# Last batch of the long convolution: the third batch's residual through ScalarE and two accumulating transfers instead of VectorE

## The chip, the cores and the metric

One core of one Trainium2 chip runs the whole program. The metric is the device time of one execution in microseconds (us). Engines are named as in the profile: PE is TensorE, PEld its weight loads, DVE is VectorE, ACT is ScalarE, POOL is GpSimd, SP is SyncE; a "q" behind a name is that engine's queue or sequencer.

## What is computed

One decoder layer with a layer norm behind each of three parts, on `x` of shape (4, 1024, 256), all in float32:

```python
x = layernorm(x + hyena(x, ...))           # two long convolutions by FFT, gates, output projection w_out
x = layernorm(x + cross_attention(x, ctx)) # 16 heads, 64 context rows a batch
x = layernorm(x + ffn(x, ...))             # quantized activations and weights, silu gate
```

The change lies in the first line, in `x + hyena(x)` and the layer norm's row sums, for one of the four batches (b = 2).

## The kernel before, in words

The program is two blocks, one behind the other. The first (`hyena`, up to about 431 us) takes the four batches b = 0 to 3 one by one. Each batch is two steps, u = 2b and u = 2b + 1. A step multiplies the input's spectrum by a filter's (`products`, DVE, with `add_products` on POOL), transforms back in two halves (`inv`, PE), combines the results (`level_one`, `level_two`, DVE) and gates them (`gate_first` on POOL for half 0, `gate_quarter` on DVE for half 1). The output of the first step is turned (`turn`, PE), copied to SBUF (`evac_turn`, ACT), split into sums (`real_sums` on POOL, `sums_of_quarters` and `turned_parts` on DVE) and transformed forward (`fwd`, PE). The output of the second step stays in `v_t` and is multiplied by `w_out` one batch later (`out_project(b - 1, ...)` inside `batch(b)`), 128 tokens by 256 columns a tile, two tiles a PSUM bank, four banks `FB[0]` to `FB[3]`.

What comes behind that projection is the residual and the norm. `x_toks` holds a batch's rows, to which `add_bias` has added `b_out`. Two ways of adding the projection exist:

- **By VectorE** (`add_residual` of the vector engine, L1277 to L1288; batches 2 and 3). Eight instructions add a tile from PSUM to `x_toks` and give the row sum with it. Each pair counts `out_used` up by one, which frees the bank.
- **By transfer** (`by_dma(b)` true; batches 0 and 1). ACT copies each bank to `out_rows` (`evac_out`, L752), which counts `out_used`. POOL issues one accumulating transfer for each of two groups of four tiles (`add_residual` of POOL, L947). `out_rows` lies in the memory of `z_cplx`, so DVE waits for both transfers (`resid_added`, L1338) before `turned_parts` writes `z_cplx`. ACT then takes the row sums from `x_toks` (`row_sums`, L757).

In either way `squares` (ACT, L764) takes eight sums of squares, `norm_factors` (POOL, L953) makes a factor and a shift of them for each group, `norm` (ACT, L782) applies these, and SP stores the rows and loads the next batch's in their place (`out_groups`, L307).

Every engine works its instructions off in the order of the code, and semaphores join them. In the last batch (b = 3, u = 6) the orders around the change are:

- **PE** (L590): `inv(6, 0)`, keys and values of the context, `inv(6, 1)`, `turn_rows(0)` and `(1)`, `out_project(2, ...)`, `queries(0)` and `(1)`, `turn(x0_t)`, `turn_rows(2)` (which waits for `out_used`), `queries(2)`, `fwd(7)`, `inv(7, 0)`, `turn_rows(3)`, `inv(7, 1)`; behind the batches `turn_rows(4)`, `queries(3)` and `(4)`, `out_project(3, ...)`.
- **ACT** (L831): `evac_inverse(6, 1)`, `evac_rows(0)` and `(1)`, `evac_queries(0)` and `(1)`, `evac_turn(7)`, `evac_rows(2)`, `evac_queries(2)`, `squares(2)`, `norm(2)`, `evac_inverse(7, 0)`.
- **POOL** (L987): `gate_first(6)`, `turned_real_sums(7)`, `norm_factors(2)`, `add_products(7)`, `add_bias(3)`, `gate_first(7)`.
- **DVE** (L1310): `level_one(6, 1)`, `level_two(6, 1)`, `add_residual(2)` (L1331), `turned_sums(7)`, `turned_parts`, `products(7)`.

`level_two(6, 1)` waits in its middle for POOL's gate (`gated`, L1234, ahead of L1236). `products` has room for two products: from the third on it waits for POOL's addition two places back (`y_ready`, L1164), and the banks of the last quarter of `fwd` come free with the fourth product (`prod_done`, L415).

Of the kernel before, what the change touches and what calls it, by code (L numbers as in the profile page):

```python
# [13 lines left out]
B, L, D = 4, 1024, 256  # L14
# [122 lines left out]
def hyena(nc, d, x1_dram, fwd_m, w_in, ident, xt_in, x1_even, left, x_toks, row_sum, row_var, ld_kv):  # L137
# [4 lines left out]
    with ExitStack() as ctx:  # L142
# [116 lines left out]
        def leads(b):  # L259
            return b >= 2  # L260

        def by_dma(b):
            return leads(b + 2) and b + 2 < B

# [101 lines left out]
        def _(pe):  # L366
# [121 lines left out]
            def out_project(b, multiplied):  # L488

                def out_tile(i, half, dt):  # L490
                    t0 = (2 * i + half) * P
                    return mm(FB[i][:, half * D:(half + 1) * D], v_t[:, dt, t0:t0 + P], w_out[:, dt, :],
                              start=(dt == 0), stop=(dt == DT - 1))

                early = 2 if by_dma(b) else 4
                pe.wait_ge(gated, 2 * b + 2)
                for i in range(early):
                    if i % 2 == 0:
                        pe.wait_ge(prod_done, multiplied - 2 + i)
                    out_tile(i, 0, 0)  # L500
                for i in range(L // P // 2):
                    pe.wait_ge(quarter_gated, 4 * (2 * b + 1) + i + 1)
                    if i >= early:
                        if i == early:
                            pair_free(b + 2, T_LEAD)
                        out_tile(i, 0, 0)
                    out_tile(i, 0, 1)
                    out_tile(i, 1, 0)
                    out_tile(i, 1, 1).then_inc(out_mm, 1)
# [170 lines left out]
        def _(act):  # L680
# [82 lines left out]

            def squares(b, groups=range(GROUPS)):  # L764
                act.wait_ge(first_level, 8 * min(2 * b + 3, 2 * B))
                if by_dma(b):
                    for g in range(GROUPS):
                        row_sums(b, g)
                    act.wait_ge(act_seq, GROUPS * G_OUT * (b + 1) + 1)
# [61 lines left out]
            def batch(b, last_one, first):  # L831
# [18 lines left out]
                else:  # L850
                    evac_rows(0, FB[0:2])
                    evac_rows(1, FB[2:4])
                    evac_queries(0, IB[0:2])
                    evac_queries(1, IB[2:4])
# [6 lines left out]
                if last_one:  # L861
                    evac_rows(2, FB[0:2])
                    evac_queries(2, FB[2:4])
                if not last_one:
                    act.wait_ge(tr_done, 4 * (u + 2))
                    taps_from(b + 1, T_X0, T_ALL)
                if not first:
                    squares(b - 1)
                if last_one:
# [20 lines left out]
        def _(pool):  # L890
# [96 lines left out]
            def batch(b, last_one, first):  # L987
                u = 2 * b
                if not first and not last_one:
                    add_left(b + 1, T_LEAD)  # L990
                    add_residual(b - 1, 0)
                gate_first(u, x0_t[:, 0, :], x0_t[:, 0, :])
                if first:
                    for t in range(T_X1, T_X0):
                        add_left(b, t)
                    for t in range(T_V, T_X0 - 1):
                        add_left(b + 1, t)
                elif not last_one:
                    add_residual(b - 1, 1)
                    add_left(b + 1, T_LEAD + 1)  # L1000
                turned_real_sums(u + 1, None if first or last_one else b + 1)
# [20 lines left out]
        def _(dve):  # L1022
# [287 lines left out]
            def batch(b, last_one, first):  # L1310
# [18 lines left out]
                else:  # L1329
                    level_two(u, 1, x0_t[:, 1, :], x0_t[:, 1, :], past_xq, u_real=u)  # L1330
                    if last_one:  # L1331
                        add_residual(b - 1)
                if not last_one:
                    for t in (T_LEAD + 1, T_V) if leads(b + 1) else range(T_V, T_X0 - 1):
                        right_tap(b + 1, t)
                turned_sums(u + 1, None if last_one else b + 1)
                if not first and not last_one:
                    dve.wait_ge(resid_added, 16 * GROUPS * b)  # L1338
# [1105 lines left out]
```

## Time and profile before

| | us |
|---|---|
| median of 3 runs | 682.3 (681.88 to 682.7) |
| the profiled execution | 682.72 |
| its span in the trace | 680.9 |
| PE busy | 650.0 (95%) |
| DVE busy | 613.7 (90%) |
| ACT busy | 384.4 (56%) |
| POOL busy | 365.1 (54%) |

The profiled execution's own time is 1.8 us more than its span, which runs from the first instruction to the last. Busy shares are means over both blocks; register, branch, semaphore and transfer-issuing instructions don't count as busy. Times in the rows below are microseconds from the span's start.

### The profile page before, as it was taken

The page shows a single profiled execution, that of the slowest core. Times are in us where ns is not written, and L with a number is a line of the kernel's source. Part 1 is how long each engine was busy: PE and PEld are TensorE (multiplying, and loading weights), DVE is VectorE, ACT ScalarE, POOL GpSimd, SP SyncE. Part 2 cuts the span into 40 slices and gives each one's busy share as a digit, 9 for nine tenths or more (in the row PEclk, how much of TensorE's full clock was granted, in tenths as well). Part 3 has the DMA queues.
Part 4 walks back from the last instruction along what each step waited for, and adds up shares of the span by engine and source line. Part 5 has one row for each costly group of instructions (what it writes and reads, how often), then busy time and mean ns, then how long its engine had stood idle before and what let it go on. Part 6 is the DMA issues. An engine that isn't in the chain of part 4 may idle for free. (4 is left out here: it accounts for less than half of the span.)

```text
span 680.9 us, 12450 instructions
## 1 busy us (share of the span) xinstructions
PE 650.0 (95%) x4268; PEld 477.6 (70%) x4284; DVE 613.7 (90%) x1241; ACT 384.4 (56%) x761; POOL 365.1 (54%) x506
## 2 busy tenths in 40 slices
PE   9999999999999999999999989888999999999996
PEld 3588765788747887568887677556777775666664
DVE  4899887999999999999999979867999979999997
ACT  4742158031358503575232633658888886888885
POOL 0633424537244753258451471654576669788786
PEclk9999999999999999999999999989999999999998
DMA  8730055231553446443753066643222221000112
GB/s 306 208 63 1 0 125 112 74 63 11 69 107 63 96 152 62 93 93 63 202 101 84 1 187 96 221 151 95 64 80 80 79 79 33 1 33 32 34 63 94
DMA packets 52680, 60.73 MB, mean 89 GB/s; under 512 B 5416, under 2 KB 46376, under 8 KB 52362
## 3 DMA queue, kind: packets, MB, share of 16 engines
q1 hardware_dynamic: 43498, 40.28, 18.3%
q0 software_dynamic: 8256, 18.86, 17.3%
q10 hardware_dynamic: 864, 0.79, 0.4%
q8 instruction: 35, 0.57, 0.3%
q14 instruction: 27, 0.22, 0.1%
HBM read 33.72 MB, written 11.53 MB: 66 GB/s over the span
## 5 line engine op out<-in xcount | busy, mean ns | idle before, releaser
L746 ACT ACTIVATE yb<-banks 128x256 f32<-128x256 f32 x64 | 24.2, 385 | 137.6 <-PE banks L445 92.4
L436 PE MATMUL banks<-inv_m,spec_y 128*128 128x256 f32 x384 | 85.5, 379 | 0.0
L472 PE MATMUL banks<-xt_in,w_in 128*128 128x512 f32 x192 | 84.5, 594 | 0.2
L436 PEld LDWEIGHTS banks<-inv_m,spec_y 128*128 128x128 f32 x384 | 73.0, 190 | 9.9
L388 PE MATMUL banks<-z_cplx,fwd_m 128*128 128x256 f32 x240 | 72.0, 381 | 3.6 <-DVE prod L1172 3.2
L389 PE MATMUL banks<-z_cplx,fwd_m 128*128 128x256 f32 x240 | 71.4, 379 | 0.0
L472 PEld LDWEIGHTS banks<-xt_in,w_in 128*128 128x128 f32 x192 | 36.1, 190 | 43.0 <-issue 40.2
L388 PEld LDWEIGHTS banks<-z_cplx,fwd_m 128*128 128x128 f32 x240 | 44.9, 190 | 11.9 <-issue 5.3
L389 PEld LDWEIGHTS banks<-z_cplx,fwd_m 128*128 128x128 f32 x240 | 45.6, 190 | 6.2
L904 POOL TENSOR_TENSOR spec_y<-prod 128x256 f32<-128x256 f32 x35 | 25.4, 727 | 42.0 <-DVE prod L1172 41.3
L2224 DVE TENSOR_REDUCE peak<-ps_score 128x16 f32<-128x1024 f32 x32 | 38.9, 1215 | 9.7 <-PE ps_score L1668 9.7
L1914 ACT ACTIVATE silu<-ps_score,gate_back 128x1024 f32<-128x1024 f32 x32 | 35.6, 1112 | 18.8 <-issue 17.4
L2274 DVE SCALAR_TENSOR_TENSOR w_raw<-ps_score,up_back,silu 128x1024 f32<-128x1024 f32 x32 | 41.0, 1281 | 1.8 <-ACT silu L1914 1.1
L1885 ACT ACTIVATE prob_t<-ps_pt 128x1024 f32<-128x1024 f32 x32 | 32.7, 1023 | 15.6 <-PE ps_pt L1678 13.5
L2228 DVE TENSOR_TENSOR prob<-ps_score,peak 128x1024 f32<-128x1024 f32 x32 | 39.2, 1224 | 1.1
L2279 DVE TENSOR_REDUCE h_peak<-w_raw 128x1 f32<-128x1024 f32 x32 | 39.0, 1220 | 1.1
L1072 DVE SCALAR_TENSOR_TENSOR z_cplx<-turned_c,sums_c 128x512 f32<-128x512 f32 x60 | 39.9, 720 | 0.0
L1879 ACT ACTIVATE prob<-prob 128x512 f32<-128x512 f32 x64 | 36.8, 624 | 4.9 <-DVE prob L2228 4.7
L404 PE MATMUL banks<-z,fwd_m 128*128 128x256 f32 x168 | 38.0, 379 | 0.9 <-issue 0.9
L1678 PE MATMUL ps_pt<-ident,prob 128*128 128x128 f32 x256 | 35.4, 282 | 3.1 <-ACT prob L1879 1.7
L2051 POOL TENSOR_TENSOR c_t<-xa_t 128x512 f32<-128x512 f32 x16 | 20.4, 1275 | 33.4 <-DMA xa_t<-inv_scratch 33.4
L404 PEld LDWEIGHTS banks<-z,fwd_m 128*128 128x128 f32 x168 | 31.8, 190 | 7.7 <-issue 3.6
(311 smaller groups left out, 1706.2 us busy)
## 6 DMA issues: line engine op xcount, KB each, us to landing
x_tok<-in_x SPq DMA_DIRECT2D x8, 512.0 KB, 4.3
x_tok<-in_b_out POOLq DMA_DIRECT2D x8, 512.0 KB, 13.9
inv_scratch<-inv_sum SPq DMA_DIRECT2D x16, 256.0 KB, 2.6
xa_t<-inv_scratch SPq DMA_DIRECT2D x16, 256.0 KB, 2.7
v_t<-left POOLq DMA_DIRECT2D x8, 511.5 KB, 5.2
x_t<-left POOLq DMA_DIRECT2D x8, 511.5 KB, 5.6
xt_in<-in_x_t SPq DMA_DIRECT2D x3, 1024.0 KB, 5.9
x_scratch<-x_tok SPq DMA_DIRECT2D x6, 512.0 KB, 4.1
```

Source lines behind the costliest of these rows:

```text
L388: mm(o, fwd_m[:, at + 2 * half + odd, :], zz[:, 0, :], start=True, stop=False)
L389: last = mm(o, fwd_m[:, at + 2 * half + 2 + odd, :], zz[:, 1, :], start=False, stop=True)
L404: last = mm(bank[:, half * D:(half + 1) * D], fwd_m[:, w + mt, :], z[:, src, mt, :], start=(mt == 0), stop=(mt == MT - 1))
L436: last = mm(bank[:, odd * 2 * P:(odd + 1) * 2 * P], spec_y[:, j + odd, part * D + h * P:part * D + (h + 1) * P], inv_m[:, o:o + 2 * P], st ...
L472: last = mm(proj_pair(b, t)[:, c * 512:(c + 1) * 512], w_in[:, k, TILES[t] * P:(TILES[t] + 1) * P], xt_in[:, k, c * 512:(c + 1) * 512], st ...
L1072: last = stt(z_cplx[:, g, odd], turned_c[:, slot], sign * factor, src[:, :, 0, :], ALU.mult, ALU.add)
L1879: fn(half, half, ACT.Exp, scale=DH ** -0.5).then_inc(exp_done, 1)
L1914: fn(silu[:, i % 2, :], ps_gate[:], ACT.Silu, scale=gate_back[:, i // CH % 2, i % CH:i % CH + 1])\
L2224: nc.vector.tensor_reduce(pk, sc, AX_X, ALU.max).then_inc(peaked, 1)
L2228: tt(prob[:, j % 2, :].rearrange("p (r h n) -> p r h n", r=STRIPS, n=NCTX), sc, pk.unsqueeze(3).broadcast_to([P, STRIPS, HEADS // STRIPS, ...
L2274: stt(hid[:, k, :], ps_up[:], up_back[:, i // CH % 2, k:k + 1], silu[:, i % 2, :], ALU.mult, ALU.mult)\
L2279: reduce(h_peak[:, k:k + 1], hid[:, k, :], AX_X, ALU.max, apply_absolute_value=True)\
```

## The change

Batch 2 goes by transfer too. `by_dma(b)` becomes true for b = 0, 1 and 2. The number of tiles that `out_project` begins ahead stays what it was for each batch, since that line now has its own condition. In the last batch ACT copies the four banks to `out_rows` between `evac_rows(1)` and `evac_queries(0)`, takes the row sums of group 0 between `evac_rows(2)` and `evac_queries(2)`, and those of group 1 at the head of `squares(2)`. POOL issues one accumulating transfer ahead of `gate_first(6)` and one behind it. DVE no longer runs `add_residual(2)`, and waits for both transfers ahead of `turned_parts`. SP's order is as it was.

```diff
         def by_dma(b):
-            return leads(b + 2) and b + 2 < B
+            return b + 1 < B
...
-                early = 2 if by_dma(b) else 4
+                early = 2 if b + 2 < B else 4
...
-            def squares(b, groups=range(GROUPS)):
+            def squares(b, groups=range(GROUPS), summed=0):
                 act.wait_ge(first_level, 8 * min(2 * b + 3, 2 * B))
                 if by_dma(b):
-                    for g in range(GROUPS):
+                    for g in range(summed, GROUPS):
                         row_sums(b, g)
                     act.wait_ge(act_seq, GROUPS * G_OUT * (b + 1) + 1)
...
                     evac_rows(0, FB[0:2])
                     evac_rows(1, FB[2:4])
+                    evac_out(b - 1)
                     evac_queries(0, IB[0:2])
                     evac_queries(1, IB[2:4])
...
                 if last_one:
                     evac_rows(2, FB[0:2])
+                    act.wait_ge(first_level, 8 * (2 * b + 1))
+                    row_sums(b - 1, 0)
                     evac_queries(2, FB[2:4])
...
                 if not first:
-                    squares(b - 1)
+                    squares(b - 1, summed=1 if last_one else 0)
...
-                if not first and not last_one:
-                    add_left(b + 1, T_LEAD)
+                if not first:
+                    if not last_one:
+                        add_left(b + 1, T_LEAD)
                     add_residual(b - 1, 0)
                 gate_first(u, x0_t[:, 0, :], x0_t[:, 0, :])
...
-                elif not last_one:
+                else:
                     add_residual(b - 1, 1)
-                    add_left(b + 1, T_LEAD + 1)
+                    if not last_one:
+                        add_left(b + 1, T_LEAD + 1)
...
                     level_two(u, 1, x0_t[:, 1, :], x0_t[:, 1, :], past_xq, u_real=u)
-                    if last_one:
-                        add_residual(b - 1)
...
-                if not first and not last_one:
+                if not first:
                     dve.wait_ge(resid_added, 16 * GROUPS * b)
                 turned_parts(u + 1 + ORDER)
```

## Rows read from the trace of the kernel before

**Rows 1.** The profile's page, busy time of each engine.
```profile
PE 650.0 (95%) x4268; PEld 477.6 (70%) x4284; DVE 613.7 (90%) x1241; ACT 384.4 (56%) x761; POOL 365.1 (54%) x506
```

**Rows 2.** Timeline of PE: start, length, engine, line, operation, output and input, [idle before, releaser].
```profile
363.14 7.17 PE L492 MATMUL banks<-w_out,v_t 128*128 128x256 f32 x32 [0.96 <-ACT spec_h L805]
...
380.97 3.67 PE L571 MATMUL banks<-spec_h,left 128*128 128x512 f32 x8 [1.18 <-ACT spec_h L805]
...
396.98 0.67 PE L388 MATMUL banks<-z_cplx,fwd_m 128*128 128x256 f32 x2 [0.97 <-DVE prod L1172]
```

**Rows 3.** Busy time in a stretch: PE, PEld, DVE, ACT, POOL, granted clock, DMA, GB/s.
```profile
397.00:430.00 33.00, 33.00 (x144) 25.84 (x144) 28.25 (x76) 11.83 (x30) 10.48 (x12) 1.00 0.60 130
```

**Rows 4.** Timeline of DVE in the last batch.
```profile
373.39 0.42 DVE L1236 TENSOR_TENSOR sums_c<-xq 128x256 f32<-128x256 f32 x1
...
376.75 0.42 DVE L1286 SCALAR_TENSOR_TENSOR x_tok<-banks,x_tok 128x256 f32<-128x256 f32 x1
...
379.50 0.69 DVE L1086 TENSOR_TENSOR sums_c<-banks,xq 128x512 f32<-128x512 f32 x1
380.10 0.68 DVE L1091 TENSOR_TENSOR sums_c<-banks,xq 128x512 f32<-128x512 f32 x1
...
394.23 0.69 DVE L1171 TENSOR_TENSOR prod<-banks,spec_h 128x512 f32<-128x512 f32 x1 [2.06 <-POOL spec_y L905]
```

**Rows 5.** Timeline of POOL in the last batch.
```profile
366.74 2.36 POOL L939 TENSOR_TENSOR x_t<-yq,x_t 128x1024 f32<-128x1024 f32 x1 [12.35 <-DVE yq L1246]
...
388.05 0.45 POOL L960 TENSOR_SCALAR rstd<-h_row_var 128x4 f32<-128x4 f32 x1 [5.18 <-ACT yc L779]
...
392.71 0.73 POOL L904 TENSOR_TENSOR spec_y<-prod 128x256 f32<-128x256 f32 x1
```

**Rows 6.** Timeline of ACT in the last batch.
```profile
372.12 0.69 ACT L817 ACTIVATE xt_in<-banks,w_in 128x512 f32<-128x512 f32 x1 [9.04 <-PE banks L571]
...
377.80 2.05 ACT L735 ACTIVATE xq<-banks 128x512 f32<-128x512 f32 x4
379.71 1.12 ACT L805 ACTIVATE spec_h<-banks 128x512 f32<-128x512 f32 x2
383.03 0.69 ACT L817 ACTIVATE x_even<-banks,w_in 128x512 f32<-128x512 f32 x1 [2.20 <-PE banks L571]
384.68 0.69 ACT L817 ACTIVATE x_even<-banks,w_in 128x512 f32<-128x512 f32 x1 [0.97 <-PE banks L571]
385.27 0.50 ACT L779 ACTIVATE yc<-x_tok,h_row_sum 128x256 f32<-128x256 f32 x1
...
390.92 4.04 ACT L786 ACTIVATE x_tok<-x_tok,shift,rstd 128x256 f32<-128x256 f32 x8
```

**Rows 7.** Timeline of ACT in the third batch (b = 2), where the transfers carry batch 1.
```profile
274.13 0.60 ACT L755 ACTIVATE z_cplx<-banks 128x512 f32<-128x512 f32 x1 [0.70 <-PE banks L492]
...
300.47 0.42 ACT L762 ACTIVATE yc<-x_tok 128x256 f32<-128x256 f32 x1
...
304.85 0.51 ACT L779 ACTIVATE yc<-x_tok,h_row_sum 128x256 f32<-128x256 f32 x1
```

**Rows 8.** POOL's issue of an accumulating transfer (b = 2); landing times of all four (L950).
```profile
275.31 0.85 POOL L950 DMA_DIRECT2D x_tok<-z_cplx  x1 [0.39 <-issue]
...
DMA to landing us min/median/max: 4.5/5.8/7.2
```

**Rows 9.** PE in block two at both clocks; the granted clock there (columns as in rows 3).
```profile
444.31 1.88 PE L1650 MATMUL ps_inv<-xa_t,left 128*128 128x512 f32 x4
...
446.78 1.09 PE L1678 MATMUL ps_pt<-ident,prob 128*128 128x128 f32 x8
...
451.55 1.71 PE L1678 MATMUL ps_pt<-ident,prob 128*128 128x128 f32 x8 [1.37 <-ACT prob_t L1885]
453.06 2.98 PE L1650 MATMUL ps_inv<-xa_t,left 128*128 128x512 f32 x4
...
453.00:454.00 1.00, 1.00 (x4) 0.48 (x3) 0.00 (x0) 0.70 (x1) 1.00 (x1) 0.50 0.00 0
```

## The prediction

> **What bounds the kernel now.** The page comes first [rows 1]: PE is busy for 95% of the span and DVE for 90%, ACT for 56%. That invites the thought that work moved from DVE to ACT is gained. These are means over two blocks, so the place of the change has to be read by itself, engine by engine, in the order in which they hand work on.
>
> The rows of PE say where time is lost around the change [rows 2]. PE waits 1.18 us at 380.97 for ACT's copy of turned rows, and 0.97 us at 396.98, ahead of the last quarter of `fwd(7)`, for a product of DVE. Behind that it doesn't wait again: from 397 to 430 PE is busy for 33.00 of 33 us [rows 3]. So whatever moves the start of that last quarter moves the end of block one by the same amount.
>
> What moves it is read backwards. DVE's third product starts at 394.23 after 2.06 us of waiting for POOL's addition [rows 4], so DVE is early there. POOL begins these additions at 392.71, without a wait of its own ahead of them, because it works at `norm_factors(2)` until then; it waited 5.18 us for ACT's sums of squares before it could begin that at 388.05 [rows 5]. ACT's squares run without a break from 385.27 to 390.92, at (390.92 - 385.27) / 8 = 0.71 us each [rows 6]. The chain that ends last in this stage is therefore: **ACT's squares, POOL's norm factors, POOL's additions, DVE's third and fourth product, PE's last quarter**. DVE's residual isn't in it.
>
> **What DVE gives up.** The eight additions stand between 376.75 and 379.50, 2.75 us [rows 4]. The next instruction, L1086, needs the first two of ACT's four copies that start at 377.80 and the one after it, L1091, needs all four, done at 379.85 (377.80 + 2.05) [rows 6]. Today L1091 starts at 380.10 [rows 4]. So of 2.75 us at most 380.10 - 379.85 = 0.25 us comes forward; the rest turns into waiting for ACT. Even the 0.25 is spent ahead of DVE's 2.06 us wait for POOL. Gain: 0. Were that cover gone, 0.25 us.
>
> **What ACT takes on.**
> - Four copies of 0.60 us [rows 7]. ACT is idle for 9.04 us up to 372.12 [rows 6], and `out_project` ends at 363.14 + 7.17 = 370.31 [rows 2]. The last copy ends near 370.9, 1.2 us before ACT's next work. Cost: 0; without that cover 0.60 us, the last copy.
> - Row sums of group 0. Eight of them took 304.85 - 300.47 = 4.38 us, 0.55 each [rows 7], so four take 2.19. They start behind `evac_rows(2)`, at 380.83, and end at 383.0; the query copy behind them starts at 383.03, after 2.20 us of waiting for PE [rows 6]. The second query copy waits 0.97 us for PE as well, so another 1 us would still be hidden. Cost: 0; without the cover 2.19 us.
> - Row sums of group 1. They stand where ACT has no idle time: the squares start at 385.27 directly behind the second query copy [rows 6]. They push the squares by 2.19 us, and these are the head of the chain. Bounds: 4 x 0.42 = 1.7 us if the read of the sum were hidden; 4 x 0.71 = 2.8 us at the squares' own pace. I take 2.19, as the row is of the very same instruction.
>
> **What POOL and the transfers take on.** The first issue needs two banks copied. A bank takes PE six of the 32 matmuls, 1.34 us, so the second bank is full at 370.31 - 2.68 = 367.6, and copied at 368.2. In the third batch the issue began 0.58 us behind the copy (275.31 - 274.73) and took 0.85 us [rows 7, 8]: here from 368.8 to 369.7. `gate_first(6)`, today at 366.74 for 2.36 us [rows 5], waits behind it and ends at 372.1 instead of 369.1. DVE needs that gate at 373.39 [rows 4], so 1.3 us of slack are left; cost 0. The second issue follows at 372.1. A transfer lands 4.5 to 7.2 us behind its issue [rows 8], so at 376.6 to 379.3. ACT needs it at 380.83, DVE only once seven instructions of the 0.69 us kind behind 379.3 are through, about 383.6. Cost 0, with 1.5 us left. POOL then idles until the turned quarters come, so `turned_real_sums` isn't late. PE's waits for `out_used` are served by ACT at 368 to 371, where DVE served them behind 378. SP is moved past nothing: it waits for `norm(2)` and stores and reloads 2.19 us later, like all else; `add_bias(3)` moves equally.
>
> A rule weighed: DVE does one of these residual steps in 2.75 / 8 = 0.34 us, ACT a row sum in 0.55 [rows 4, 7]. The Trainium skill, page "ScalarE: Activation LUTs", section "Rules for kernel authors", says that additions belong on VectorE and not on ScalarE. Read as a plain trade of engine time (8 x 0.55 + 4 x 0.60 against 2.75) it would make 4.1 us of loss; the rows above hide all of it but four row sums.
>
> **The sum.** 0 from DVE, 0 from the copies and group 0, +2.19 from group 1, 0 from the transfers. POOL's norm factors, its additions and the third product move with the squares: 392.71 to 394.9, 394.23 to 396.4, PE's last quarter from 396.98 to 399.2. From there PE is full to the end of the block, and block two starts as much later with the same work. 682.72 us of the profiled execution become 684.9. That execution lies 0.4 us over the median of 682.3, so I forecast **684.5 us** for the median, 0.3% slower. A difference of 0.2% (1.4 us) is about what a measurement of this kernel can tell from no change.
>
> **The rivals.**
>
> *The clock falls as well: slower by 3.3 to 3.9 us.* PE's idle time ahead of its last quarter grows from 0.97 to 0.97 + 2.19 + up to 0.25 = 3.2 to 3.4 us. This trace shows such a fall once: after an idle time of 1.37 us among small matmuls the granted clock is 0.50 (1.2 of 2.4 GHz), and four matmuls take 2.98 instead of 1.88 us, eight turning ones 1.71 instead of 1.09 [rows 9], 1.1 to 1.7 us lost. Against it: today's wait of 0.97 us between the same large matmuls left the clock at 1.00 throughout [rows 2, 3]. With 682.3 + 2.19 + 1.1 to 1.7 it gives 685.6 to 686.2. The Trainium skill, page "TensorE: Matmul & The Clock Gate", section "HAM oscillation — how this bites in real kernels", says that waits of TensorE between groups of matmuls bring its clock to half and that the throttled time then costs half of itself. By that rule, the one fall in this trace agrees. Chance 0.28.
>
> *DVE is the bound after all: faster by up to 2.75 us.* It is the busiest engine beside PE, and the removed work lies in a stretch where it never pauses. It decides only if L1086 and L1091 don't wait for ACT's copies, and if POOL isn't late; 679.6 us. The wait of 2.06 us for POOL speaks against it. With part of it: 680 to 681.5. Chance 0.05.
>
> *Not slower: the loss is given back in block two.* The fall of the clock at 452 cost 1.7 us [rows 9]. It hangs on how a wait of PE falls there; if block two, 2.2 us later, escapes it, the time is 684.5 - 1.7 = 682.8 us, not to be told from before. It decides if PE's wait at 450 stays within what left the clock alone elsewhere. Against it: the three runs before lie within 0.8 us. A smaller price of the row sums, or slack that I overlooked behind the norm factors, would end here too. Chance 0.12.
>
> *A wait takes the place of DVE's work: slower by more.* If the gate behind POOL's first issue is over 1.3 us late, or the transfers over 1.5 us, DVE's `level_two` or ACT's row sums stand still and PE's turning waits. At the 7.2 us end plus another 2 us of queueing it costs some 1 us more, 685.5; two such make 687. Chance 0.05.
>
> The forecast itself keeps 0.50.
>
> **How the numbers follow.** Forecast with its bounds (+1.5 to +2.9): 683.8 to 685.2. The range takes in the clock's case up to 686.2 and reaches 683.3 below; left out are most of the faster and given-back cases (0.15) and the far end of the late wait, under 0.2 together. Chances: faster 0.05, the same 0.12, slower 0.50 + 0.28 + 0.05 = 0.83.
>
> **What the changed profile would show.** ACT: four L755 rows between 366 and 371, four L762 rows from about 380.8, four more from 385.3, squares from about 387.5. POOL: transfers at 368.8 and 372.1, the gate at 369.7, norm factors from 390.2, additions from 394.9. DVE: L1086 just behind 378.9 after an idle time, no idle time ahead of L1236 or L1108, and a wait for POOL of 4.2 to 4.5 us (2.06 + 2.19 + up to 0.25) ahead of the third product. PE: its wait ahead of the last quarter grown to 3.2 to 3.4 us. The forecast is wrong if additions start before 394 or if PE's 33 full us become more than 33. A granted clock under 1.00 between 397 and 405 is the first rival's mark.

## The result, and the profile after

The change takes **686.41 us** (median of 6 runs, 685.97 to 688.19), the kernel before 682.77 us in the same measurement (681.88 to 683.24): ratio 1.0057, 95% interval 1.0045 to 1.0069. It is 3.6 us slower, and the forecast of 684.5 with its range up to 686.2 lies below it. The profiled execution took 686.07 us with a span of 684.3; before it was 682.72 and 680.9. Lines behind the change stand 3 to 5 higher than before: L1186 is L1191, L1086 is L1091, L1236 is L1241, L1172 is L1177, L939 is L942, L950 is L953, L960 is L963, L904 is L907.

The page's busy times, to be read against [rows 1]:

```profile
PE 650.6 (95%) x4268; PEld 477.6 (70%) x4284; DVE 613.8 (90%) x1225; ACT 391.0 (57%) x781; POOL 366.8 (54%) x508
```

ACT gained 6.6 us of work, as it should. But DVE has 16 entries less and is busy for as long as before (613.8 against 613.7), although 2.75 us of additions are gone. Something else on DVE must have grown by as much. The timeline of DVE shows it:

```profile
369.39 3.02 DVE L1191 TENSOR_TENSOR sums_c<-turned_c 128x128 f32<-128x128 f32 x1
372.33 0.28 DVE L1192 TENSOR_TENSOR sums_c<-turned_c 128x128 f32<-128x128 f32 x1
...
376.15 0.42 DVE L1241 TENSOR_TENSOR sums_c<-xq 128x256 f32<-128x256 f32 x1
...
377.83 0.42 DVE L1255 TENSOR_TENSOR x_t<-yq,x_t 128x256 f32<-128x256 f32 x1
...
380.36 0.69 DVE L1091 TENSOR_TENSOR sums_c<-banks,xq 128x512 f32<-128x512 f32 x1 [0.77 <-ACT xq L735]
...
397.69 0.69 DVE L1176 TENSOR_TENSOR prod<-banks,spec_h 128x512 f32<-128x512 f32 x1 [4.27 <-POOL spec_y L908]
```

One subtraction of `level_one`'s rotations, of 128x128 elements, takes 3.02 us where its neighbour of the same kind takes 0.28. Everything behind it on DVE is 2.7 us late: L1241 starts at 376.15 instead of 373.39 [rows 4]. The additions that were removed bring most of that back, not all: L1091 starts at 380.36 instead of 379.50, and it waits for ACT's copy, itself late. POOL's timeline shows what ran beside the long subtraction:

```profile
368.96 0.90 POOL L953 DMA_DIRECT2D x_tok<-z_cplx  x1 [14.53 <-ACT z_cplx L755]
369.59 2.66 POOL L942 TENSOR_TENSOR x_t<-yq,x_t 128x1024 f32<-128x1024 f32 x1
371.89 1.20 POOL L953 DMA_DIRECT2D x_tok<-z_cplx  x1
...
391.65 0.20 POOL L963 TENSOR_SCALAR rstd<-h_row_var 128x4 f32<-128x4 f32 x1 [7.30 <-ACT yc L779]
...
396.17 0.73 POOL L907 TENSOR_TENSOR spec_y<-prod 128x256 f32<-128x256 f32 x1
```

The gate runs from 369.59 to 372.25, the subtraction from 369.39 to 372.41. Before, the gate ran from 366.74 to 369.10 [rows 5], beside DVE's work on PSUM banks, and was over before the rotations began. In the records the subtraction starts 0.20 us ahead of the gate, so they don't settle which of the two was first.

PE's timeline gives the price at each place:

```profile
363.16 7.17 PE L492 MATMUL banks<-w_out,v_t 128*128 128x256 f32 x32 [0.96 <-ACT spec_h L805]
...
378.40 2.17 PE L463 MATMUL banks<-ident,x_t 128*128 128x128 f32 x16 [1.20 <-DVE x_t L1255]
...
400.42 1.01 PE L388 MATMUL banks<-z_cplx,fwd_m 128*128 128x256 f32 x2 [3.17 <-DVE prod L1177]
401.23 1.06 PE L389 MATMUL banks<-z_cplx,fwd_m 128*128 128x256 f32 x2
...
405.64 1.89 PE L445 MATMUL banks<-inv_m,spec_y 128*128 128x256 f32 x8
...
436.29 0.73 PE L1671 MATMUL ps_score<-w_in,xt_in 32*128 32x128 f32 x16 [1.14 <-PEq L142]
...
456.70 1.09 PE L1681 MATMUL ps_pt<-ident,prob 128*128 128x128 f32 x8 [1.37 <-ACT prob_t L1888]
```

The same places in the kernel before, PE and then DVE:

```profile
377.01 1.91 PE L463 MATMUL banks<-ident,x_t 128*128 128x128 f32 x16
...
400.51 1.89 PE L445 MATMUL banks<-inv_m,spec_y 128*128 128x256 f32 x8
...
431.16 0.73 PE L1668 MATMUL ps_score<-w_in,xt_in 32*128 32x128 f32 x16 [1.15 <-PEq L142]
```

```profile
375.07 0.42 DVE L1250 TENSOR_TENSOR x_t<-yq,x_t 128x256 f32<-128x256 f32 x1
```

And ACT's timeline in the change, the first query copy behind the row sums of group 0 and the first of the squares:

```profile
384.48 0.69 ACT L817 ACTIVATE x_even<-banks,w_in 128x512 f32<-128x512 f32 x1 [0.19 <-PE banks L571]
...
388.88 0.51 ACT L779 ACTIVATE yc<-x_tok,h_row_sum 128x256 f32<-128x256 f32 x1
```

`out_project` starts where it did, 363.16 against 363.14 [rows 2]. PE then waits 1.20 us for DVE's gated quarter ahead of its turning at L463, a wait that it didn't have before. DVE's first gated quarter (L1255, before L1250) starts at 377.83 instead of 375.07, 2.76 us later. Before, that quarter was ready 1.5 us before PE, which still had queries to do, came to it; so only 378.40 - 377.01 = 1.39 us reach PE's turning. From there the delay goes on through ACT's copies to the squares, which start 388.88 - 385.27 = 3.61 us later [rows 6]: the gate and the row sums of group 1 lie on one chain and add. The last quarter starts at 400.42, 3.44 us later than 396.98 [rows 2], and its first matmuls take 1.06 us a pair instead of 0.59. It lasts 405.64 - 400.42 = 5.22 us; before it lasted 400.51 - 396.98 = 3.53. The windows over this stretch and over block two, with columns as in [rows 3]:

```profile
400.00:401.00 1.00, 0.58 (x2) 0.52 (x3) 0.71 (x2) 0.00 (x0) 1.00 (x2) 0.81 0.64 61
401.00:402.00 1.00, 1.00 (x4) 0.82 (x3) 0.99 (x3) 0.00 (x0) 0.90 (x3) 0.50 0.79 148
...
457.00:458.00 1.00, 1.00 (x9) 0.85 (x8) 0.88 (x1) 0.79 (x3) 1.00 (x2) 1.00 0.00 0
```

The granted clock is 0.50 behind PE's wait of 3.17 us, and it is 1.00 in block two where before it fell to 0.50 [rows 9], although PE waits 1.37 us there in both traces (456.70, and 451.55 before). That block starts at 436.29 instead of 431.16, 5.1 us later, and lasts 684.3 - 436.29 = 248.0 us instead of 680.9 - 431.16 = 249.7.

So the traces give this account: +3.44 us at the start of the last quarter, +1.69 for the clock in that quarter, -1.7 for the fall in block two that doesn't come. That is 3.4 us in the span, and 3.6 in the medians. What has to be tested is how the 3.44 divide and whether the causes named are causes.

### The profile page after: what moved, and what is told of

Same layout as the page of the kernel before. It is cut to its first block and busy times, and to the rows that moved or that the text cites. A ratio compares the mean times of both kernels' runs of the same rounds, so it can differ in the third digit from the quotient of the medians.

```text
span 684.3 us, 12458 instructions
## 1 busy us (share of the span) xinstructions
PE 650.6 (95%) x4268; PEld 477.6 (70%) x4284; DVE 613.8 (90%) x1225; ACT 391.0 (57%) x781; POOL 366.8 (54%) x508
## 5 line engine op out<-in xcount | busy, mean ns | idle before, releaser
L472 PE MATMUL banks<-xt_in,w_in 128*128 128x512 f32 x192 | 84.5, 594 | 0.3
L388 PE MATMUL banks<-z_cplx,fwd_m 128*128 128x256 f32 x240 | 72.9, 386 | 5.5 <-DVE prod L1177 5.2
L389 PE MATMUL banks<-z_cplx,fwd_m 128*128 128x256 f32 x240 | 72.3, 383 | 0.0
L472 PEld LDWEIGHTS banks<-xt_in,w_in 128*128 128x128 f32 x192 | 36.1, 190 | 43.2 <-issue 40.2
L907 POOL TENSOR_TENSOR spec_y<-prod 128x256 f32<-128x256 f32 x35 | 25.5, 728 | 43.6 <-DVE prod L1177 42.8
L1176 DVE TENSOR_TENSOR prod<-banks,spec_h 128x512 f32<-128x512 f32 x40 | 27.5, 688 | 12.6 <-POOL spec_y L908 7.0
```

Source lines behind the costliest of these rows:

```text
L388: mm(o, fwd_m[:, at + 2 * half + odd, :], zz[:, 0, :], start=True, stop=False)
L389: last = mm(o, fwd_m[:, at + 2 * half + 2 + odd, :], zz[:, 1, :], start=False, stop=True)
L472: last = mm(proj_pair(b, t)[:, c * 512:(c + 1) * 512], w_in[:, k, TILES[t] * P:(TILES[t] + 1) * P], xt_in[:, k, c * 512:(c + 1) * 512], st ...
```

## The experiments

**Theory 1:** moved behind the first transfer's issue, the gate on POOL runs beside DVE's rotations and shuts DVE out, 1.3 us at the last quarter; the row sums of group 1 cost the other 2.2; PE's longer wait then lowers the clock. **Theory 2**, the rival: the transfers and their issue disturb DVE. **Theory 3:** the whole loss is the row sums, and the long subtraction is hidden, as the forecast had it for the gate. The start of the last quarter is compared as an offset from the start of `out_project` (L492), since what comes ahead differs by up to 1.6 us between the traces (363.0 to 364.6). Most of this is there from the program's start, in code that no edit touches: PE's first group of L472 starts at 6.83 us before and at 8.21 in the trace of experiment 4. Before it is 396.98 - 363.14 = 33.84, in the change 37.26.

**1. The gate ahead of both transfers** (`gate_ahead`, from the change).

```diff
-                if not first:
-                    if not last_one:
-                        add_left(b + 1, T_LEAD)
+                if not first and not last_one:
+                    add_left(b + 1, T_LEAD)
                     add_residual(b - 1, 0)
                 gate_first(u, x0_t[:, 0, :], x0_t[:, 0, :])
+                if last_one:
+                    add_residual(b - 1, 0)
```

> The change with one swap: in the last batch POOL runs gate_first(6) ahead of both transfers instead of between them. Theory 1 (the gate, which reads SBUF on POOL from 369.6, shuts out VectorE's additions that read SBUF twice): the gate goes back to 366.7, the 3.02 us addition of rotations() goes back to 0.28 us, PE's turning of x0_t starts at 377.0 instead of 378.4, ACT's row sums of group 1 at 385.3 instead of 386.7, PE's last quarter near 399.0, 1.4 us earlier than in the change. Theory 2 (the issue of the transfers or their writes slow VectorE): the transfers still fall at 367 to 373, and VectorE still loses about 2.7 us. The clock theory says that PE's wait stays 3.2 us, so the last quarter of fwd(7) still takes about 5.2 us instead of 3.5. Time: 684.7 to 685.3 by theory 1, 686.4 by theory 2.

Measured: 685.66 us (683.22 to 686.55, 12 runs), ratio 1.0029, interval 1.0015 to 1.0044; theory 1 had 684.7 to 685.3, 0.4 us less. POOL's timeline:

```profile
367.50 2.36 POOL L942 TENSOR_TENSOR x_t<-yq,x_t 128x1024 f32<-128x1024 f32 x1 [12.33 <-DVE yq L1252]
369.81 0.90 POOL L953 DMA_DIRECT2D x_tok<-z_cplx  x1
```

and DVE's:

```profile
370.12 0.28 DVE L1192 TENSOR_TENSOR sums_c<-turned_c 128x128 f32<-128x128 f32 x1
```

The subtraction is back at 0.28 us, with the first issue and its transfer beside it: theory 2 falls. The offset of the last quarter is 399.73 - 363.91 = 35.82, so **the gate's place cost 37.26 - 35.82 = 1.44 us**. Yet in the traced execution block one ended no sooner. PE's timeline says why:

```profile
399.73 1.19 PE L388 MATMUL banks<-z_cplx,fwd_m 128*128 128x256 f32 x2 [3.16 <-DVE prod L1178]
...
406.18 1.89 PE L445 MATMUL banks<-inv_m,spec_y 128*128 128x256 f32 x8
```

The last quarter now lasts 6.45 us, with the clock at 0.50 from the first matmul on, so the clock ate what the gate gave. The twelve times lie in two groups, five at 683.22 to 683.51 and seven at 685.6 to 686.55. A second trace of the same kernel:

> A second trace of the kernel with the gate ahead of both transfers, whose twelve times fall in two groups (683.2 to 683.5 and 685.6 to 686.6). The trace of the slow group had the clock at 0.50 from 398 to 405 through the whole last quarter. If this execution is of the fast group, its clock falls late, or not at all, in the last quarter, which then takes 3.5 us or a little more; if of the slow group, it looks like the first.

It took 687.53 us and its trace has the same picture (0.50 through the whole quarter). So the lower group has no trace. The mean clock listed with each run doesn't explain it either: it is 0.993 in the traced executions and in the one other of 686.5, but 0.997 in the five of 685.6 to 686.0, as in four of the five lower ones. What parts the groups by 2.4 us stays open; the 1.44 us are read from the offset, not from the medians.

**2. Without the row sums of group 1** (`no_sums`, from the change).

```diff
-                    act.wait_ge(act_seq, GROUPS * G_OUT * (b + 1) + 1)
+                    act.wait_ge(act_seq, GROUPS * G_OUT * (b + 1) + 1 - (G_OUT if summed == GROUPS else 0))
...
-                    squares(b - 1, summed=1 if last_one else 0)
+                    squares(b - 1, summed=GROUPS if last_one else 0)
```

> The change without the four row sums of group 1 of batch 2 (these sums are left out, so group 1 is normalised with stale sums). If ACT's squares head the chain: squares start at 386.7 instead of 388.9, POOL's additions at 394.0 instead of 396.2, PE's wait ahead of its last quarter 1.0 us instead of 3.2, and the clock stays at 1.00 there, so block one ends 2.15 + 1.7 = 3.9 us sooner, 684.3 - 3.9 = 680.4 of span if block two stays as it is, up to 682 if the clock falls in block two again. Rival (VectorE's late products are the bound since the gate came late): VectorE's second product ends at 393.4, so POOL's additions could not start before 392 and the gain is the same 2.15; a bound elsewhere would show less than 2 us.

Measured: 683.18 us (682.15 to 685.22, 12 runs), ratio 1.0009, interval 0.9998 to 1.0021. PE's timeline:

```profile
398.44 0.67 PE L388 MATMUL banks<-z_cplx,fwd_m 128*128 128x256 f32 x2 [1.02 <-DVE prod L1177]
```

Offset 398.44 - 363.35 = 35.09, so **the row sums cost 37.26 - 35.09 = 2.17 us**. The long subtraction is still there (3.02 us), and with PE's wait back at 1.02 us the clock stays at 1.00: theory 3 falls, since 35.09 - 33.84 = 1.25 us remain without row sums.

**3. Both** (`gate_no_sums`).

> Both edits: gate ahead of both transfers, and the row sums of group 1 left out. If the two costs are all of the change's loss, block one ends where it did before the change: PE's last quarter at 397.0, block two at 431.2, time 682.8, the same as before. If the transfers or the copies on ACT cost something of their own, it stays over that by as much.

Measured: 682.08 us (681.82 to 683.45, 11 runs), ratio 0.9995, interval 0.9984 to 1.0005. Offset 397.52 - 363.87 = 33.65, that of before less 0.2. Nothing else of the change costs anything: the copies, group 0's row sums and the transfers were free. Against this kernel the gate's place costs 35.09 - 33.65 = 1.44 us once more. The 0.2 us are taken up below.

**4. The gate late in the kernel before** (`gate_late`), with no transfer anywhere near.

```diff
+                if last_one:
+                    pool.wait_ge(out_mm, 4 * (b - 1) + 3)
                 gate_first(u, x0_t[:, 0, :], x0_t[:, 0, :])
```

> The kernel before (no transfers for batch 2), with one wait added: in the last batch POOL's gate_first(6) waits until the third bank of out_project(2) is full, so it runs from about 369.1 to 371.5 as in the change. Theory 1 (the gate itself shuts VectorE out): one addition of rotations() takes about 2.4 to 3 us instead of 0.28 us without any transfer near. Theory 2 (transfers): it stays at 0.28 us. By theory 1 VectorE's residual then ends at about 382.2, 1.8 us behind the point where ACT's copies let it go on, so this kernel loses more than 1.5 us: its products start at 392.4 instead of 389.7, POOL's first additions wait for them, and the time is 684.5 to 685.5.

Measured: 684.99 us (682.69 to 685.42, 12 runs), ratio 1.0024, interval 1.0012 to 1.0037. POOL's timeline:

```profile
370.42 2.35 POOL L939 TENSOR_TENSOR x_t<-yq,x_t 128x1024 f32<-128x1024 f32 x1 [14.71 <-PE banks L492]
```

and DVE's:

```profile
370.33 0.41 DVE L1213 TENSOR_TENSOR sums_c<-banks,yb 128x256 f32<-128x256 f32 x1
370.66 2.26 DVE L1188 TENSOR_TENSOR sums_c<-turned_c 128x128 f32<-128x128 f32 x1
372.84 0.28 DVE L1189 TENSOR_TENSOR sums_c<-turned_c 128x128 f32<-128x128 f32 x1
```

The same subtraction ends 0.15 us behind the gate, whenever the gate runs, and an operation with a PSUM bank among its inputs takes 0.41 us as always. Offset 399.63 - 364.46 = 35.17, 1.33 us over before. The 1.33 us come by another way than in the change, though, because DVE's residual still stands behind the gate here: PE waits 0.41 us for the gated quarter and 0.46 us for the residual to free its banks. So this run shows that the gate alone shuts DVE out, and its price isn't a second measurement of the 1.44. In this trace block two also has a fall of the clock (454 to 458).

**5. The clock: PE kept at work through its wait** (`warm`, from the change).

```diff
                     fwd_step(u + ORDER, q)
+                    if u == 2 * B - 1 and q == 2:
+                        for _ in range(3):
+                            mm(IB[3][:, :], fwd_m[:, 0, :], z[:, Z4].rearrange("p m d -> p (m d)"), start=True, stop=True)
```

> The change, and PE runs three more matmuls of 512 columns (2.6 us, results never used) in its 3.17 us wait ahead of the last quarter of fwd(7). Clock theory (the wait makes the clock fall): the granted clock stays 1.00 there, the last quarter takes 3.5 us instead of 5.2 though it starts at 400.4 as in the change, and block two starts near 434.6 instead of 436.3. The median falls by up to 1.7 us from the change's, to 684.7, or by less if the clock now falls in block two in more of the runs. Rival (the last quarter is slow for another reason, for instance the accumulating or storing transfers beside it): it still takes 5.2 us and nothing changes.

Measured: 685.52 us (685.32 to 686.23, 5 runs), ratio 1.0044, interval 1.0032 to 1.0056. PE's timeline and the window:

```profile
398.30 2.74 PE L423 MATMUL banks<-z,fwd_m 128*128 128x512 f32 x6
401.64 0.67 PE L388 MATMUL banks<-z_cplx,fwd_m 128*128 128x256 f32 x2 [0.60 <-DVE prod L1180]
```

```profile
400.00:404.00 4.00, 3.40 (x14) 2.32 (x13) 3.67 (x7) 0.00 (x0) 3.81 (x7) 1.00 0.54 126
```

The last quarter comes no sooner (offset 401.64 - 364.37 = 37.27), but lasts 3.53 us at a clock of 1.00 instead of 5.22, and block two starts 71.44 us behind `out_project` instead of 73.13. The transfers and DVE's work are the same as in the change, so the fall hangs on PE's idle time, and its price is **1.69 us**. The median fell by 0.9 us only, not to the 684.7 that was expected at best; in this execution `out_project` started 364.37 - 363.16 = 1.21 us later than in the change's.

**6. Both the gate ahead and the filled wait** (`gate_warm`).

> The change with the gate ahead of both transfers and with the three additional matmuls. Only the four row sums of group 1 are then left of the loss: block one ends 2.1 to 2.2 us later than in the kernel before, at 433.3 for the start of block two, the time is 684.5 to 685.0, 0.3% over that of before, which is what the prediction had for the whole change. If row sums cost less by themselves than the chain says, it is under 684.

Measured: 683.44 us (683.02 to 684.78, 11 runs), ratio 1.0013, interval 1.0005 to 1.0022. Block one is 1.99 us longer than before, the row sums' share; block two takes 682.3 - 434.45 = 247.85 us, without the fall that costs the kernel before 1.7 us in its trace. The expectation of 684.5 to 685.0 left that give-back out, which would account for a lower time.

**7 and 8. Hiding the row sums by moving the norm factors back.** `before_split` is the kernel before with `norm_factors(2)` behind the second of the four additions, `gate_split` the change with gate ahead and the same.

```diff
+                    if norms is not None and j == 1:
+                        norm_factors(norms)
...
-                if last_one:
-                    norm_factors(b - 1)
-                add_products(u + 1)
+                add_products(u + 1, norms=b - 1 if last_one else None)
```

> The kernel before, with POOL's norm_factors(2) moved behind the first two additions of add_products(7). If ACT's squares, through POOL's norm factors, head the chain in the kernel before too, then DVE's third product no longer waits for them: it starts at 392.4 instead of 394.2, PE's wait of 0.97 us ahead of its last quarter goes, and block two starts 1.0 us sooner, at 430.2: 681.7. Rival (DVE's products, which wait for POOL two places back, are the bound anyway): POOL's additions from the third on come 3.2 us later than they could, DVE waits there instead, and nothing is gained, 682.6 or up to 1 us more.

> The change with the gate ahead of both transfers and with norm_factors(2) behind the first two additions of add_products(7). If this takes both causes of the loss off the chain (VectorE shut out by the gate; the row sums ahead of the squares), PE's wait ahead of its last quarter is gone, its clock stays at 1.00 and block two starts no later than before the change, 430.3 to 431.5: 681.6 to 682.8. POOL would begin the norm factors of group 1 only when the squares end at 393.1, so its third addition starts near 396.9 and DVE's fifth product at 398.4. Rival (POOL's late additions now bound DVE's last products and inv(7, 0)): 683.5 to 684.5.

Measured: 687.77 us (685.66 to 689.29, 6 runs), ratio 1.0071, interval 1.0053 to 1.0089, and 689.24 us (685.1 to 690.52, 6 runs), ratio 1.0084, interval 1.0062 to 1.0106. Both expectations missed. In `before_split` PE's wait ahead of the last quarter did go, as meant, and `inv(7)` starts at 399.17 instead of 400.51. But the norm factors begin at 393.80 instead of 388.05, and they also feed ACT's normalized rows (395.65 instead of 390.92 [rows 6]), then SP's stores of them (first issue 397.75 instead of 393.02), then the loads behind these stores on the same queue. Block two starts 437.29 - 363.00 = 74.29 us behind `out_project` instead of 68.02. SP's queue of `before_split`, PE's timeline, and POOL's:

```profile
397.75 0.36 SPq L312 DMA_DIRECT2D x_scratch<-x_tok  x1
...
406.36 0.37 SPq L304 DMA_DIRECT2D x_tok<-in_x  x1
406.78 0.53 SPq L341 DMA_DIRECT2D spec_h<-x_scratch  x1
```

```profile
418.46 1.94 PE L560 MATMUL banks<-ident,spec_h 128*128 128x128 f32 x8 [3.38 <-DMA spec_h<-x_scratch]
```

```profile
417.11 1.27 POOL L946 DMA_DIRECT2D x_tok<-in_b_out  x1 [10.51 <-DMA x_tok<-in_x]
```

SP loads the second `x_tok` at 406.36 instead of 401.66, PE waits 3.38 us for `spec_h`, and POOL's second transfer goes out at 417.11 instead of 405.83. The norm factors stand on two chains, and the second, through SP's queue, was the dearer one.

Not all of the 6.27 us is that chain. `gate_split`'s traced execution, its fastest of six, has the same wait and no fall of the clock; its PE:

```profile
419.38 1.07 PE L560 MATMUL banks<-ident,spec_h 128*128 128x128 f32 x8 [3.39 <-DMA spec_h<-x_scratch]
```

Its granted clock is 1.00 in every window of 1 us from 413 to 423, where that of `before_split` is 0.50 from 418 to 423. From the end of the wait to block two `before_split` takes 437.29 - 418.46 = 18.83 us and `gate_split` 435.36 - 419.38 = 15.98. So the clock cost 2.85 us of the 6.27, and a wait of 3.4 us brought it down in one trace and not in the other.

**9. The row sums by themselves** (`four_more`): the kernel before, with four more row sums of ACT in front of the squares.

```diff
+                if last_one:
+                    act.wait_ge(first_level, 8 * (2 * b + 1))
+                    act.wait_ge(out_used, 4 * b)
+                    for t in range(G_OUT):
+                        act.wait_ge(act_seq, GROUPS * G_OUT * (b - 1) + 1 + t)
+                        fn(yc[:, 1, :], x_toks[:, 1, t, :], ACT.Copy, accum_out=yc[:, 2, t:t + 1]).then_inc(act_seq, 1)
```

> The kernel before, with nothing moved, and ACT taking four more row sums of batch 2 (results never used) at the head of squares(2), behind VectorE's residual. This is the term of the prediction by itself: squares start 2.2 us later, POOL's additions at 394.9, PE waits 3.1 to 3.2 us ahead of its last quarter. By the clock theory that wait alone is enough: in part or all of the executions the granted clock falls to 0.50 ahead of or in the last quarter, which then takes up to 5.2 us. Median 684.8 to 686.0. If the clock doesn't follow from PE's wait but from the transfers of the change, it stays at 1.00 and the median is near 684.5.

Measured: 684.35 us (682.93 to 686.82, 12 runs), ratio 1.003, interval 1.0019 to 1.0041. PE's timeline and the window:

```profile
399.32 0.67 PE L388 MATMUL banks<-z_cplx,fwd_m 128*128 128x256 f32 x2 [2.89 <-DVE prod L1178]
```

```profile
399.00:403.00 4.00, 3.68 (x17) 3.30 (x18) 2.75 (x5) 0.00 (x0) 3.90 (x7) 1.00 0.79 238
```

Offset 399.32 - 363.59 = 35.73, 1.89 us over before: this is the forecast's one mechanism without the other two. The clock stayed at 1.00 behind a wait of 2.89 us here, where it fell behind 3.16 and 3.17. Length alone doesn't decide, as the two waits of 3.4 us above show, and no run says what does. Five of the twelve times, at 685.36 to 686.82, lie well above the traced 683.7, and none of these was traced.

**10. The change rearranged** (`spread`). The gate goes ahead of both transfers; the row sums of group 0, two at a time, go into ACT's waits for PE from 374 to 377; its squares go into ACT's wait from 380.5 to 383. Only group 1's row sums and squares are left behind the last query copy.

```diff
...
+                    if c == 1:
+                        if t == 0:
+                            act.wait_ge(first_level, 8 * (2 * B - 1))
+                        row_sums(B - 2, 0, 2 * t, 2 * t + 2)
...
-                    act.wait_ge(first_level, 8 * (2 * b + 1))
-                    row_sums(b - 1, 0)
+                    squares(b - 1, (0,), summed=GROUPS, sums=G_OUT)
...
-                    squares(b - 1, summed=1 if last_one else 0)
+                    squares(b - 1, (1,) if last_one else range(GROUPS), summed=1 if last_one else 0)
```

> The change with ACT's passes where ACT waits for PE: the gate ahead of both transfers, two row sums of group 0 ahead of each copy of evac_queries(1), the four squares of group 0 between evac_rows(2) and evac_queries(2), and only the row sums and squares of group 1 (eight passes, 5.0 us, where the kernel before has eight squares, 5.6 us) behind evac_queries(2). The two transfers count on different semaphores, so that the first can be used when it has landed (373.6, 4.5 us behind its issue). If the loss is where the theory puts it, squares end at 390.3, POOL's additions start 0.5 us sooner than before the change (392.1), PE's wait is under 1 us, the clock stays at 1.00: 681.8 to 682.5, the same as before or up to 0.1% faster. If a transfer lands later than 375, ACT waits for it, evac_queries(1) is late and PE's turning with it: up to 684.

Measured: **681.26 us** (680.22 to 682.49, 8 runs) against 682.61 (20 runs), ratio 0.9979, interval 0.9969 to 0.9989. ACT's timeline:

```profile
374.22 0.41 ACT L765 ACTIVATE yc<-x_tok 128x256 f32<-128x256 f32 x1
...
380.52 0.56 ACT L782 ACTIVATE yc<-x_tok,h_row_sum 128x256 f32<-128x256 f32 x1
```

POOL's, and PE's:

```profile
383.34 0.26 POOL L969 TENSOR_SCALAR rstd<-h_row_var 128x4 f32<-128x4 f32 x1 [0.61 <-ACT yc L782]
...
390.05 0.19 POOL L969 TENSOR_SCALAR rstd<-h_row_var 128x4 f32<-128x4 f32 x1 [4.49 <-ACT yc L782]
...
391.79 0.73 POOL L913 TENSOR_TENSOR spec_y<-prod 128x256 f32<-128x256 f32 x1
```

```profile
396.05 0.67 PE L388 MATMUL banks<-z_cplx,fwd_m 128*128 128x256 f32 x2 [0.40 <-DVE prod L1184]
```

Group 0's norm factors are done by 386, so only group 1's stand between the squares and the additions, which begin at 391.79 instead of 392.71 [rows 5]. PE's wait is 0.40 us and the offset 396.05 - 362.99 = 33.06, 0.78 under before. The rest of the gain in this trace (span 678.4) is block two without the fall at 452.

**11. The change once more**, for the clock.

> A second trace of the change. Its six times lie between 686.0 and 688.2. The 3.02 us addition, PE's 3.2 us wait and a fall of the clock in the last quarter should be there again, as they don't hang on chance but for the place of the fall; if this execution is one of 687 or more, it has a second fall in block two.

It took 686.38 us, with the same picture: gate of 2.67 us at 369.65, PE's wait 3.16, clock at 0.50 from 401 to 404.

## Why the prediction was wrong, point by point

- **DVE's additions, gain 0: right, for a reason that only half holds.** It named the wait for ACT's copies. That wait is there (0.77 us at 380.36), but most of the 2.75 us went to the long subtraction.
- **ACT's copies and group 0, cost 0: right.** They end at 384.30, and the query copy behind them still waits 0.19 us for PE. Experiment 3 shows the same by its offset.
- **Group 1's row sums, +2.19: right.** 2.17 us, measured twice (change less `no_sums`, `gate_ahead` less `gate_no_sums`), and 1.89 us in `four_more`, which has the 0.2 us below in it. The chain named behind them held link by link.
- **The gate and the transfers, cost 0: the step that failed.** The prediction read "`gate_first(6)`, today at 366.74 for 2.36 us, waits behind it and ends at 372.1 instead of 369.1. DVE needs that gate at 373.39, so 1.3 us of slack are left; cost 0." The times were right: it ended at 372.25. But the gate was costed as a product with a due time, not as an occupant beside which DVE works. It shut DVE out for 2.7 us; half of that was hidden behind the queries that PE still had to do, and 1.44 us reached PE's last quarter (experiments 1 and 3). The Trainium skill, page "SBUF — State Buffer", section "SBUF: two separate sides", says that VectorE and GpSimd share a pair of SBUF ports, and that where VectorE has two SBUF inputs and GpSimd's operation reads SBUF, whichever starts first holds it for the whole instruction. By that rule, the trace agrees: the subtraction has two SBUF inputs and waited until 0.16 us behind the gate, the operations with a PSUM input didn't wait. Of the part on who starts first the records show no clear case in the change, where the subtraction's begins 0.20 us sooner. It was also to be read in the trace of before, 45 us behind the change, where the next gate of 2.36 us runs from 414.32 to 416.68 beside the same rotation. POOL and DVE of the kernel before:

```profile
414.32 2.36 POOL L939 TENSOR_TENSOR v_t<-yq,x_odd 128x1024 f32<-128x1024 f32 x1 [7.21 <-DVE yq L1246]
```

```profile
369.36 0.28 DVE L1186 TENSOR_TENSOR sums_c<-turned_c 128x128 f32<-128x128 f32 x1
...
415.60 1.23 DVE L1186 TENSOR_TENSOR sums_c<-turned_c 128x128 f32<-128x128 f32 x1
```

- **The clock, a rival at 0.28: it happened.** The size was right too (1.1 to 1.7 forecast, 1.69 measured, in `gate_ahead`'s two traces 2.92). The argument against it, that 0.97 us of wait had left the clock alone, said nothing about 3.17. It also counted one fall in the trace of before, where a second lies at the program's end (granted clock 0.57 and 0.50 from 677 to 679). The Trainium skill, page "TensorE: Matmul & The Clock Gate", section "HAM oscillation — how this bites in real kernels", warns of waits between groups of matmuls; the change, `gate_ahead` and `warm` agree, `four_more` with its 2.89 us and `gate_split` with its 3.39 us at a clock of 1.00 show that such a wait doesn't always cost.
- **Given back in block two, a rival at 0.12: it happened as well.** The fall at 452 is escaped and gives 1.7 us in the trace. But the condition that was named, PE's wait at 450, doesn't tell: it is 1.37 us before, with the fall, and 1.37 us in the change, without. That this rival came true is luck. The cases were treated as excluding each other, but they add: 2.17 + 1.44 - 0.2 + 1.69 - 1.7 = 3.4 us, against 3.35 between the profiled executions. The loss by the clock and the gain in block two cancel here to 0.05 us, which is luck as well. So of the 1.9 us between the forecast of 684.5 and the 686.41 measured, the gate is 1.44, and 0.5 is that the kernel before came out at 682.77 and not at 682.3.
- **The -0.2.** The additions moved by 3.46 us where ACT's squares moved by 3.61. POOL's norm factors of group 0 took 2.84 us before (388.05 to 390.89), with 0.45 us for the first operation [rows 5], and those of group 1 began at 390.97, just behind them. In the change they took 1.82 us, with 0.20 for the first, and POOL then waited 0.96 us for ACT. From the end of the squares to the first addition it is 1.93 us before and 1.83 in the change. That gives 0.1 of the 0.2 us; why the operations were shorter is open.
- **The signs named for an error served.** "PE's 33 full us become more than 33" and "a granted clock under 1.00 between 397 and 405" are both there; additions began at 396.17, not 394.9, which points to the gate.

## What to carry to other kernels

Before a step is moved on one engine, lay its new interval beside the other engine's timeline: a POOL operation of 2.4 us is harmless beside VectorE operations that read PSUM and stops one that reads SBUF twice, and the page counts the stopped one as busy. Give ACT's work to its idle stretches by name: in `spread` the four row sums of group 1 still stand in front of its squares, but the four row sums and the four squares of group 0 lie where ACT waited for PE, and the whole is 0.2% faster than before. Cases that can happen together are added, not weighed against each other, when the range is made.

## What the hardware showed that was not expected

- A 128x128 subtraction of VectorE took 3.02, 2.26 and 1.23 us instead of 0.28 while a 128x1024 multiplication of POOL ran; it ended some 0.15 us behind it each time. POOL's own issue of a transfer beside it did nothing.
- In the change the gate itself took 2.66 us instead of 2.36. It begins 0.27 us before the record of the first issue ends (368.96 + 0.90 against 369.59); in `gate_late`, with no issue ahead of it and the same subtraction beside it, it kept its 2.35. In `before_split` and `gate_split` the next gate's record begins 0.49 and 0.52 us before that of an issue ends, and takes 2.87 and 2.90. Each time the gate ends 2.4 us behind the issue's end, so part of its record may be waiting; no run tests it.
- A wait of PE of 3.2 us brought the granted clock to 0.50 in all four executions traced with one (the change twice, `gate_ahead` twice), for 1.7 or 2.9 us of loss; 2.7 us of matmuls whose result nobody reads kept it at 1.00. But of two waits of 3.4 us one brought it down (`before_split`) and one didn't (`gate_split`), and the wait of 1.37 us in block two is there in all fourteen traces, with a fall in three of them.
- Block two took 249.5 to 249.8 us in three traces, each with a fall of the clock in it (before, `gate_late`, `before_split`), and 247.85 to 248.4 us in the other eleven, without one there (some, like the kernel before, show one in their last 3 us). A fall that comes and goes is worth 1.7 us in these traces, as much as the gate and more than a single run can tell; so parts of a loss were compared by offsets within block one, not by totals. In the medians it weighs less: of 35 executions of the kernel before, 17 have the traced one's mean clock of 0.995 (median 682.9 us), and 12 have 0.999 (682.0 us).
